# Second layer's first projection by block of rows, with transposes inside it

**Profile.** The page is one execution under the profiler, slowest core; times in us unless marked ns, Lnnn a source line. Parts: engine busy times, 40 slices in busy tenths (PEclk is TensorE's granted clock), DMA queues, the critical chain, the costliest instruction groups (busy, mean ns, idle before and its releaser), DMA issues.

```text
span 1127.9 us, 9907 instructions
## 1 busy us (share of the span) xinstructions
PE 1004.0 (89%) x3356; PEld 547.4 (49%) x3356; DVE 346.6 (31%) x947; ACT 210.2 (19%) x445; POOL 319.0 (28%) x247
## 2 busy tenths in 40 slices
PE   3999999999999989999779999289999999963983
PEld 2555555555555445444456655144444555452321
DVE  4233472155000458212230111320220555481002
ACT  2113221111111158300111111101011100022410
POOL 3587887788888500000001000200000000001201
PEclk9999999999999999999769999679999999965996
DMA  9956655544544610130638885643232022297994
GB/s 204 254 95 148 130 112 131 146 97 89 135 98 108 214 56 1 38 112 19 242 115 299 327 334 209 218 156 112 94 108 97 7 86 75 74 329 288 380 325 170
DMA packets 64284, 175.83 MB, mean 156 GB/s; under 512 B 22784, under 2 KB 23392, under 8 KB 64112
## 3 DMA queue, kind: packets, MB, share of 16 engines
q1 hardware_dynamic: 39424, 148.13, 40.7%
q0 software_dynamic: 20960, 15.63, 7.9%
q10 hardware_dynamic: 3856, 11.52, 2.7%
HBM read 161.73 MB, written 13.52 MB: 155 GB/s over the span
## 4 chain that ended last, share of the span: by engine, by line
PE 48%; POOL 21%; DMA 11%; issue 9%; DVE 8%; ACT 1%; SPq 0%; DVEq 0%; POOLq 0%
PE bank L963 17%; PE bank L1160 7%; POOL n_hi L506 6%; POOL n_lo L506 6%; PE bank L939 4%; POOL w_lo L506 4%; POOL w_hi L506 4%; PE bank L952 4%; PE bank L1185 3%; PE bank L1375 3%; PE bank L1358 3%; DMA n_hi<-G 3%; DMA n_lo<-count,ridx 2%; DMA Y<-xs,idx 2%; DMA n_hi<-count,ridx 2%
## 5 line engine op out<-in xcount | busy, mean ns | idle before, releaser
L952 PE MATMUL bank<-xnT,ring 128*128 128x384 f32 x896 | 292.0, 486 | 3.6 <-DMA ring<-in_stream 1.7
L952 PEld LDWEIGHTS bank<-xnT,ring 128*128 128x128 f32 x896 | 170.0, 190 | 122.6 <-issue 2.4
L559 POOL DMA_INDIRECT Y<-xs,idx x12 | 11.4, 953 | 576.7 <-DMA xs<-Y 283.5
L963 PE MATMUL bank<-ring,xnT 128*128 128x512 f32 x288 | 126.3, 601 | 0.7 <-ACT xnT L647 0.7
L963 PE MATMUL bank<-ring,Y 128*128 128x512 f32 x240 | 104.7, 594 | 0.8 <-DVE Y L1901 0.8
L963 PEld LDWEIGHTS bank<-ring,xnT 128*128 128x128 f32 x288 | 55.4, 193 | 70.4 <-issue 69.3
L506 POOL DMA_INDIRECT n_lo<-count,ridx x48 | 83.8, 1746 | 18.7 <-issue 13.7
L506 POOL DMA_INDIRECT n_hi<-count,ridx x48 | 80.2, 1671 | 16.2 <-issue 13.7
L952 PE MATMUL bank<-Y,ring 128*128 x256 | 82.7, 486 | 0.0
L1160 PE MATMUL bank<-ring,Y 128*128 128x352 f32 x256 | 79.2, 468 | 0.7 <-issue 0.7
L963 PEld LDWEIGHTS bank<-ring,Y 128*128 128x128 f32 x240 | 45.2, 190 | 58.5 <-issue 56.3
(11 more groups left out here) (270 smaller groups left out, 1016.0 us busy)
## 6 DMA issues: line engine op xcount, KB each, us to landing
ring<-in_stream SPq DMA_DIRECT2D x144, 512.0 KB, 3.7
ring<-in_up SPq DMA_DIRECT2D x32, 704.0 KB, 5.8
Y<-in_stream SPq DMA_DIRECT2D x18, 512.0 KB, 14.0
G<-in_stream SPq DMA_DIRECT2D x16, 512.0 KB, 12.3
ring<-in_dn SPq DMA_DIRECT2D x7, 1024.0 KB, 5.8
ys<-Y ACTq DMA_DIRECT2D x12, 512.0 KB, 6.9
rows<-keys SPq DMA_DIRECT2D x10, 512.0 KB, 5.6
xnT<-in_stream SPq DMA_DIRECT2D x6, 512.0 KB, 14.9
```

The source lines that it names most:

```text
L559: pool.indirect_dma_start(dst, None, src, bass.IndirectOffsetOnAxis(ap=idx[:, col:col + 1], axis=0))\
L952: last = pe.matmul(bank[to][:, 0:N], ring[:, r, k * P:(k + 1) * P], rhs(k), start=(k == 0), stop=(k == KB - 1))
L963: last = pe.matmul(bank[2 + 3 * half + b][:], lhs(k0 + k, b), ring[:, r, k * 512:(k + 1) * 512], start=(start and k == 0), stop=(stop and ...
```

**Starting point.**

| what | value |
|---|---|
| time, median of 3 runs | 1129.6 us (1129.23 to 1130.72) |
| profiled execution, its own time | 1129.68 us |
| its span in the trace | 1127.9 us |
| TensorE (PE) busy | 1004.0 us, 89% |
| VectorE (DVE) busy | 346.6 us, 31% |
| ScalarE (ACT) busy | 210.2 us, 19% |
| GpSimd (POOL) busy | 319.0 us, 28% |
| granted TensorE clock, mean | 0.94 |

**Reference program.**

```python
def _L1_gnn_ref(x, W, a, src, dst):
    h = x @ W
    a_l, a_r = (a[0, :d], a[0, d:])
    al = h @ a_l
    ar = h @ a_r
    e = jnp.exp(-jax.nn.leaky_relu(al[src] + ar[dst], negative_slope=NEG_SLOPE))
    rowsum = jax.ops.segment_sum(e, src, num_segments=N)
    h_prime = jax.ops.segment_sum(e[:, None] * h[dst], src, num_segments=N)
    h_prime = h_prime / (rowsum[:, None] + EPS)
    return jax.nn.elu(h_prime)
...
    x = x + _L0_ffn_ref(_layernorm(x, axis=-1)[None], L0_ffn_wqkv, L0_ffn_w1, L0_ffn_w2)[0]
    xn = _layernorm(x, axis=-1)
    x = x + _L1_gnn_ref(xn, L1_gnn_W, L1_gnn_a, src, dst) + _L1_mix_ref(xn[None], L1_mix_W_Q, L1_mix_W_K, L1_mix_W_V, L1_mix_W_fc, L1_mix_gamma, L1_mix_beta)[0]
```

**Patch.** The first projection of the second layer is computed block by block. TensorE transposes block 0, multiplies it with the four chunks of each half, and transposes block 1 after block 0's first half and block 2 after its second; blocks 1 and 2 follow. All eight chunks stay in their slots until block 2 has used them. ScalarE evicts in the same order and puts the evictions of the transposed blocks 1 and 2 between those of block 0's two results. VectorE starts on each block of `h` when its two halves are evicted. The loads of the eight chunks no longer wait for the gathered rows (`back_in`). Several semaphores are merged into three, with offsets for their thresholds.

```diff
             sp.wait_ge(M0.up_used, 4 * NE)
-            for b in range(NB):
-                sp.wait_ge(back_in[b], 32)
             for r in range(6):
                 load(r, CH_L1 + r)
...
             act_experts(M0)
             act_overflow(R0, O0, 0, 0, ROUNDS)
-            for b in range(NB):
+            seed(4, 0, 1)
+            evict_block(TP0 + 2 * NB, 0)
+            for b in range(1, NB):
                 seed(4 + b, b, b + 1)
-                evict_block(TP0 + 2 * NB, b)
-
-            evict_N(CH_L1, YN(0), ACT.Copy, h_done)
-            evict_N(CH_L1 + 8, YN(2), ACT.Sigmoid, k_done)
+            for b in range(NB):
+                for half in range(2):
+                    if b < NB - 1:
+                        act.wait_ge(block_done, D_W + 2 * b + half + 1)
+                    else:
+                        act.wait_ge(chunk_used, CH_L1 + 4 * half + 4)
+                    act.activation(YN(0)[:, b, half * 512:(half + 1) * 512],
+                                   bank[2 + 3 * half + b][:], ACT.Copy).then_inc(hkv_done, 1)
+                    if b == 0:
+                        evict_block(TP0 + 2 * NB, half + 1)
+            evict_N(CH_L1 + 8, YN(2), ACT.Sigmoid, hkv_done)
...
-            def block_rows(b, slots, lhs, arrived, start, stop):
+            def block_rows(b, slots, lhs, arrived, start, stop, half=1):
...
-                        last = pe.matmul(bank[5 + b][:], lhs(2 * (r % 4) + k, b), ring[:, r, k * 512:(k + 1) * 512],
+                        last = pe.matmul(bank[2 + 3 * half + b][:], lhs(2 * (r % 4) + k, b), ring[:, r, k * 512:(k + 1) * 512],
...
-            for b in range(NB):
-                turn_block(T_LN3, 2 * NB, b)
-            pe.wait_ge(t_evicted, T_LN3 + 2 * NB)
-            layer_N(0, xtok, arr(0), lambda half: None)
-            layer_N(0, xtok, arr(1), lambda half: pe.wait_ge(h_done, 3 * half + 3))
+            turn_block(T_LN3, 2 * NB, 0)
+            for b in range(NB):
+                pe.wait_ge(t_evicted, T_LN3 + 2 * b + 2)
+                for half in range(2):
+                    block_rows(b, range(4 * half, 4 * half + 4), xtok, arr(0)(half), True, True, half)
+                    if b == 0:
+                        turn_block(T_LN3, 2 * NB, half + 1)
+            layer_N(0, xtok, arr(1), lambda half: pe.wait_ge(hkv_done, 2 * NB - 1 + half))
...
             v.wait_ge(l1_rows_in, 48)
-            v.wait_ge(h_done, 6)
             h = YN(0)
             for b in range(NB):
+                v.wait_ge(hkv_done, 2 * b + 2)
```

More of the change, by code:

```diff
@@ L86 @@
 T_FE = T_Q + 8
+D_W = NB - 1
+D_FC = D_W + 2 * (NB - 1)
+N_K = 2 * NB
+N_V = N_K + 2 * NB
+PR_KV = 2 * NB
+PR_NUM = PR_KV + 8
 EW, GL, G2, ZE, EL, AF = range(1, 7)
@@ L294, in program @@
         x2_done = sem("x2_done")
[L295 to L303, removed]
+        hkv_done = sem("hkv_done")
+        product_ready = sem("product_ready")
+        product_taken = sem("product_taken")
         zf_done = sem("zf_done")
@@ L461, in load_b2 @@
                         .then_inc(b2_in, 16)
-            sp.wait_ge(num_taken, 8)
+            sp.wait_ge(product_taken, PR_NUM + 8)
             for r in range(SLOTS):
@@ L874, in _ @@
             act_overflow(R0, O0, 0, 0, ROUNDS)
+            seed(4, 0, 1)
+            evict_block(TP0 + 2 * NB, 0)
+            for b in range(1, NB):
+                seed(4 + b, b, b + 1)
             for b in range(NB):
-                seed(4 + b, b, b + 1)
-                evict_block(TP0 + 2 * NB, b)
-            evict_N(CH_L1, YN(0), ACT.Copy, h_done)
-            evict_N(CH_L1 + 8, YN(2), ACT.Sigmoid, k_done)
+                for half in range(2):
[8 more added lines that the diff above has]
+            evict_N(CH_L1 + 8, YN(2), ACT.Sigmoid, hkv_done)
             act.wait_ge(act_input, ZE)
@@ L887, in _ @@
                                    bank[2 + 3 * half + b][:].rearrange("p (a c) -> p a c", a=4),
-                                   ACT.Copy).then_inc(v_done, 1)
+                                   ACT.Copy).then_inc(hkv_done, 1)
             act.wait_ge(act_input, EL)
@@ L1285, in _ @@
             last.then_inc(pe_output, 1)
-            layer_N(0, xtok, arr(2), lambda half: pe.wait_ge(k_done, 3 * half + 3))
+            layer_N(0, xtok, arr(2), lambda half: pe.wait_ge(hkv_done, N_K + 3 * half + 3))
             pe.wait_ge(pe_input, CETS)
@@ L1293, in _ @@
             for half in range(2):
-                pe.wait_ge(v_done, 3 * half + 3)
+                pe.wait_ge(hkv_done, N_V + 3 * half + 3)
                 for b in range(NB):
@@ L1298, in _ @@
                                          h[:, db, half * 512:(half + 1) * 512], start=(db == 0), stop=(db == NB - 1))
-                    last.then_inc(agg_ready, 1)
+                    last.then_inc(product_ready, 1)
             K = YN(2)
@@ L1302, in _ @@
                 if a == 0:
-                    pe.wait_ge(agg_taken, 1)
+                    pe.wait_ge(product_taken, 1)
                 if a >= 2:
-                    pe.wait_ge(kv_taken, a - 1)
+                    pe.wait_ge(product_taken, PR_KV + a - 1)
                 for b in range(NB):
@@ L1308, in _ @@
                                      start=(b == 0), stop=(b == NB - 1))
-                last.then_inc(kv_ready, 1)
+                last.then_inc(product_ready, 1)
             def attend(a):
@@ L1314, in attend @@
                 if a < 2:
-                    pe.wait_ge(agg_taken, 6)
+                    pe.wait_ge(product_taken, PR_KV)
                 else:
-                    pe.wait_ge(num_taken, a - 1)
+                    pe.wait_ge(product_taken, PR_NUM + a - 1)
                 for to, what in ((5 + 2 * (a % 2), ksbd), (4 + 2 * (a % 2), kvbd)):
                     last = pe.matmul(bank[to][:, 0:N], what[:, a, :], YT(1)[:, a, :], start=True, stop=True)
-                last.then_inc(num_ready, 1)
+                last.then_inc(product_ready, 1)
             for m in range(KB):
                 if m == 0:
-                    pe.wait_ge(kv_taken, 8)
+                    pe.wait_ge(product_taken, PR_NUM)
                 chunk_T(m, lambda k: xnT[:, k, :], T_Q + m - 1, arr(3)(m), m % 2)
@@ L1331, in fc_first @@
                 if k == 0 and b == 2:
-                    pe.wait_ge(num_taken, 7)
+                    pe.wait_ge(product_taken, PR_NUM + 7)
             for kk in range(4):
                 if kk == 3:
-                    pe.wait_ge(num_taken, 8)
+                    pe.wait_ge(product_taken, PR_NUM + 8)
                 chunk_N(kk, tok(2), 2 * kk, 0, arr(4)(kk), kk == 0, kk == 3, fc_first if kk == 0 else None)
@@ L1874, in _ @@
             v.memset(V1[:, :, :, P:P + 2], 1.0)
-            v.wait_ge(agg_ready, 1)
+            v.wait_ge(product_ready, 1)
             step(ts(rsm, bank[1][:, 0:NB], 1e-5, None, ALU.add))
@@ L1880, in _ @@
                 for b in range(NB):
-                    v.wait_ge(agg_ready, 3 * half + b + 1)
+                    v.wait_ge(product_ready, 3 * half + b + 1)
                     ts(t_[:, b, half * 512:(half + 1) * 512], bank[2 + 3 * half + b][:], rsi[:, b:b + 1], None,
-                       ALU.mult).then_inc(agg_taken, 1)
-            v.wait_ge(agg_taken, 6)
+                       ALU.mult).then_inc(product_taken, 1)
+            v.wait_ge(product_taken, PR_KV)
             ts(Y[:, 5, :], Y[:, 4, :], 0.0, None, ALU.min).then_inc(act_input, 1)
             for a in range(8):
-                v.wait_ge(kv_ready, a + 1)
+                v.wait_ge(product_ready, PR_KV + a + 1)
                 tt(kvbd[:, a, :], bank[a % 2][:, 0:P], bd, ALU.mult)
-                ts(ksbd[:, a, :], bd, bank[a % 2][:, P:P + 1], None, ALU.mult).then_inc(kv_taken, 1)
+                ts(ksbd[:, a, :], bd, bank[a % 2][:, P:P + 1], None, ALU.mult).then_inc(product_taken, 1)
             v.wait_ge(act_output, EL)
@@ L1896, in _ @@
             for a in range(8):
-                v.wait_ge(num_ready, a + 1)
+                v.wait_ge(product_ready, PR_NUM + a + 1)
                 r_ = rden[:, a % 2, :]
@@ L1900, in _ @@
                 step(v.reciprocal(r_, r_))
-                tt(YT(2)[:, a, :], bank[4 + 2 * (a % 2)][:, 0:N], r_, ALU.mult).then_inc(num_taken, 1)
+                tt(YT(2)[:, a, :], bank[4 + 2 * (a % 2)][:, 0:N], r_, ALU.mult).then_inc(product_taken, 1)
             z3 = YN(3)
@@ L1911, in _ @@
                 if b < NB - 1:
-                    v.wait_ge(block_done, NB + b)
+                    v.wait_ge(block_done, D_FC + b + 1)
                 else:
```

**Estimate beforehand.** The prediction took a serial chain of gather, normalise, transpose and evict to bound the kernel up to the first projection, and TensorE from there. 1129.6 - 10.5 + 0.8 = 1119.9 us, range 1117.2 to 1123.5.

**After the run.** Change in run time: -0.74%.

| | kernel before | kernel after |
|---|---|---|
| median of 7 runs | 1131.05 us (1129.23 to 1133.93) | 1123.45 us (1121.05 to 1125.02) |
| profiled execution, its own time | 1129.68 us | 1123.96 us |
| its span | 1127.9 us | 1122.1 us |
| mean granted TensorE clock | 0.940 | 0.943 |

The ratio after to before is 0.9926, 95% interval 0.9909 to 0.9943: the change made the kernel 7.6 us faster by the medians.

The account below looks back on a forecast made before the run.

Parts of the forecast that it names:

- 10.5 us gained: First projection: sum of the earlier start, the added transposes and the unchanged slow first stretch, 10.5 us gained.
- 0.8 us lost: Before the gathers: the early weight loads touch the last store, whose end releases the gathers; 0.8 us taken for that.
- the base: Whole kernel before the change: 1129.6 us, the time from which the forecast's gain and loss were counted.
- 12.5 was forecast: First projection's start: block 0's sixteen matmuls can begin at about 729.9 us, 12.5 us earlier.
- two blocks' transposes: Inside the first projection: added transposes of two blocks, about 1 us each at full clock, minus 2.0.
- the slow first stretch: Start of the first projection: costs 2.5 us before and should cost as much again, only earlier.
- the inner transposes find their input: Inside the first projection: a block's matmuls last about 13.7 us, VectorE's blocks come 6 us apart, so input is waiting.
- the next projection finds its weights: Last block: a slot comes free in about 1.7 us, one is needed in about 5.1 us: no stall.
- which store the loads meet: Before the gathers: six loads can start near 697.6 us, 4.2 MB last until about 712 us, touching the last store.
- The strongest way to the other side: Before the gathers: loads go wholly ahead of last store and gathers, 14.6 us lost, 1133.7 us; chance of slower 0.03.

**Why the prediction of a faster kernel was right, and where its sum missed.**

The forecast was 1119.9 us, from 10.5 us gained and 0.8 us lost; the medians gave 1123.45 us against 1131.05 us, 7.6 us gained. The direction and the cause of the gain were right. Of the 3.55 us between forecast and measured time, 1.45 us lie in the base: the kernel before took 1131.05 us here, and the forecast had started from 1129.6 us. The other 2.1 us are the sum's. The early loads cost 3.58 us where 0.8 was put down, and the gain behind the gathers was 11.16 us where 10.5 was put down. That the second error made good 0.7 us of the first was luck. The price was more than four times the forecast one, and the time came out only 0.05 us below the upper end of the stated range, 1123.5 us.

**Main cause: the first projection starts behind block 0 and not behind block 2.** In the kernel before, TensorE's first matmul of the projection started 28.27 us after the first gather (714.10 to 742.37 us), waiting for three blocks in turn to be normalised, transposed and evicted. In the kernel after it is 15.71 us (721.35 to 737.06 us): 12.56 us earlier, where 12.5 was forecast. With the row order kept and the loads held back as before the change, the kernel took 1118.14 us against 1129.32 us, ratio 0.990 (0.9883 to 0.9916): the gain is there without the early loads. The merged semaphores and VectorE's start by blocks were not undone by themselves; the trace puts the gain at TensorE's earlier start.

**What the order costs inside.** The forecast took two blocks' transposes at 1.0 us each and an unchanged price for the slow first stretch. From 745.90 to 746.78 us and from 753.65 to 754.52 us the transposes took 0.9 us each. The slow first stretch is a matter of TensorE's clock, which was granted at 0.50 (1.2 GHz) after the engine's idle stretch behind the last expert. Windows of the kernel after (stretch, busy time of PE, PEld, DVE, ACT and POOL, granted clock, DMA share, GB/s):

```profile
730.00:740.00 10.00, 4.91 (x12) 2.96 (x13) 8.80 (x21) 1.60 (x4) 0.00 (x0) 0.50 0.26 107
740.00:750.00 10.00, 10.00 (x29) 4.87 (x29) 6.24 (x12) 1.78 (x4) 0.57 (x1) 0.96 0.16 51
```

The first half of block 0 took 8.84 us (737.06 to 745.90 us) where the second took 6.87 us: 2.0 us for the slow clock. Before the change the whole projection was 2.3 us longer than six times 6.87. With both transposes, 1.75 us, and 0.35 us less for the slow stretch, 12.56 - 1.75 + 0.35 = 11.16 us was gained from the gather to the last eviction; the forecast's 10.5 was 0.7 too low.

**No wait inside.** It was expected that the inner transposes find their input and that the next projection finds its weights, though slots come free only in the last block. Both held: TensorE ran from 737.06 us through the first projection and into the second at 781.99 us without a gap. VectorE's earlier start on `h` bought nothing, since its result is first used behind the second projection: VectorE was done at 786.2 us and TensorE took it up at 823.19 us, in this trace:

```profile
785.47 0.68 DVE L1871 TENSOR_SCALAR G<-k,al 128x128 f32<-128x128 f32 x3
...
823.19 0.83 PE L1296 MATMUL bank<-G,k 128*128 128x128 f32 x6
```

**The step that failed: which store the loads meet.** The forecast had 4.2 MB of weights on the DMA engines for 14.6 us and let them touch only the last store of expert rows, for 0.8 us. The length was right: they were issued from 701.47 us and the engines were busy with them until about 716 us. But the store they met was the one before the last. It was issued at 707.75 us, in the middle of them, and landed after 9.0 us; in the kernel before it was issued at 704.08 us and took 3.6 us. That issue already lay inside the 697.6 to 712 us in which the forecast had the loads under way. The issues of this store (KB each, us from issue to landing), after and then before:

```profile
ys<-Y ACTq DMA_DIRECT2D x1, 512.0 KB, 9.0
```

```profile
ys<-Y ACTq DMA_DIRECT2D x1, 512.0 KB, 3.6
```

Its source buffer is the one that the last expert's output is evicted into. So ScalarE, which had waited 5.53 us for TensorE before, now waited 9.12 us for the store: 3.59 us more, which is the whole 3.58 us by which the gathers came later. The last store itself was issued at 717.95 us, behind the loads, and landed in 2.6 us as before.

That this costs time, and is not drift between executions, was shown by the early loads alone in the old order: 1132.88 us against 1129.32 us, ratio 1.003 (1.0018 to 1.0043), with the same wait of ScalarE on the store, 8.94 us. With only half of the weights loaded early, in the new order, the store landed after 3.8 us, the wait was 5.53 us again, for TensorE, and the kernel took 1117.79 us, ratio 0.9898 (0.988 to 0.9916). The sum with the right price is -11.16 + 3.58 = -7.58 us.

The Trainium skill, "DMA: Bandwidth & Descriptors", section "Issuing engines are not separate DMA queues", says that DMAs started by the scalar, sync or gpsimd engine run on the same 16 DMA engines and interleave. The trace agrees as to the shared engines: a store issued by ScalarE went from 3.6 to 9.0 us when SyncE's loads were under way.

**The strongest way to the other side** was that the loads go wholly ahead of the last store and the gathers, for 14.6 us. It was the right kind of harm with the wrong size: only one store was held up, for 9.0 - 3.6 = 5.4 us, and of that 1.8 us was hidden behind TensorE's last matmuls.

**What to carry to other kernels.**

Where a serial preparation by blocks (normalise, transpose, evict) stands ahead of a long matmul stage whose weights fit in memory, let the first block's matmuls start alone and put the other blocks' transposes between them: here that gave 11.16 us, with 1.75 us of transposes already taken off. Before a load is moved earlier, list the stores that will be in flight beside it and what each landing releases, a source buffer for the next eviction as well as a later gather; bytes with slack can take time from bytes without. Move forward only as much as the consumer needs first: half of these weights early, and half behind the gathers, left neither wait, and the kernel took 1117.79 us.

**What the hardware showed beyond this.**

A store of 512 KB did not get an even share beside queued loads of 512 KB from the start. DMA queues of the kernel after, 710 to 711 us (queue, kind: packets, MB, share of the time of 16 engines, where about 100% is all of them busy; q1 carries SyncE's loads, q10 ScalarE's store):

```profile
q1 hardware_dynamic: 83, 0.29, 103.6%
```

the same for 711 to 712 us:

```profile
q1 hardware_dynamic: 87, 0.32, 91.2%
q10 hardware_dynamic: 2, 0.01, 2.0%
```

and for 713 to 714 us:

```profile
q10 hardware_dynamic: 52, 0.21, 55.5%
q1 hardware_dynamic: 47, 0.17, 42.0%
```

The store was issued at 707.75 us, and none of its packets moved before 711 us; from then on both queues moved packets side by side. The same start delay stands in the second execution of the changed kernel (issued at 703.19 us, no packet before 707 us, landed after 8.6 us) and with the early loads alone (issued at 702.86 us, none before 706 us, landed after 8.8 us). In the kernel before, with no loads under way, the store issued at 704.08 us had moved 0.44 MB by 706 us:

```profile
q10 hardware_dynamic: 107, 0.44, 54.7%
```

The Trainium skill, "DMA: Bandwidth & Descriptors", section "Queues, rings and completion order", says that each DMA engine takes turns between the queues that it has work for, packet by packet. From 712 us the trace agrees, with both queues moving packets in each microsecond; for the 3 us before 711 us, it shows q1 alone. The measurement decides the price here, and what held the store's first packet back stays open: no run here separates it.
